# First batch normalised and turned in halves, and a new order for the last batch, in a 16-batch attention and int8 feed-forward kernel

## The chip, the cores and the metric

The kernel runs on one core of one Trainium2 chip. The metric is the device time of one execution in microseconds (us); less is better.

## What is computed

The reference makes, for 16 batches of 128 rows and 1024 columns, a state-space convolution kernel `h`, and puts one block on it:

```
h = s4d_kernel(log_dt, x, B, inv_A_real, A_imag, 1024)          # (16, 128, 1024) f32
h = h + attention(layernorm(h), wq, wk, wv, wo)                 # 32 heads of 32, causal, rotary
h = h + int8_ffn(layernorm(h), qweight, wscale, bias)           # row-wise int8 quantisation, bias
```

The int8 part takes each row's largest magnitude, divides it by 127, rounds the row to integers, multiplies by the int8 weights and scales back.

## The kernel before

There are two blocks of instructions, one after the other. The first makes `h` for all batches on TensorE in f32, stores it in DRAM (`k_dram`) and prepares three weight matrices. The second, which is what the change touches, works through the batches 0 to 15 (`LAST` is 15), each as one tile of 128 partitions by 1024 columns.

Values that go into a matmul are split in two f16 parts. ScalarE (ACT) makes the high part by a copy, GpSimd (POOL) makes the low part by a subtraction (`low`, L786), and then SyncE (SP) issues a DMA that transposes both parts into the layout that TensorE (PE) wants. So the words `_high`, `_low` and `_turned` in the names are three stages on three engines: `normed` is the normalised input (tiles `xs`, then `xt`), `queries` and `keys` (`qs`, then `qt`, `kt`), `probabilities` (`psp`, then `pt`), `outputs` (attention outputs in two halves of 512 columns: `osp`, then `ot`). `quantised_turned` transposes the rounded int8 values `q8`, which lie in the same memory as the second half of `osp`, into `q8t`.

Each batch has eight waves `w` of four heads. On PE, `scores(b, hf)` makes the scores of four waves, `weigh(b, w)` weighs the values of a wave, `projected(b, hf)` is the output projection, `ffn(b, hf)` the int8 product (as bf16). On VectorE (DVE), `maxima` masks the scores and finds row maxima, `normalise` divides by the sum, `residual`, `residual_normed`, `row_largest`, `quantise` and `ffn_out` do the second half of the block; POOL makes the inverse square root between (`inverse_root`) and adds the bias (`add_bias`). Batches overlap: the projection, the residual and the quantisation of batch i-1 stand in the waves 3 to 7 of batch i, its feed-forward product in wave 0 of batch i+1.

Each engine's order is written out by hand, as a loop over i and w with the same tests on every engine; semaphores link them. All DMAs, loads, stores and transposes, are issued by SP, in its own order. The tables `LAST_SOFTMAX` and `LAST_WEIGH` (L610, L611) say in which wave slots the softmax waves and the weighing of batch 15 are done:

```python
LAST_SOFTMAX = ((0,), (1,), (2, 3), (4,), (5, 6), (7,), (), ())
LAST_WEIGH = ((), (), (0,), (1, 2), (3,), (4, 5, 6, 7), (), ())
```

Ahead of the loop, SP issues ten loads of 512 KB (eight blocks of `wo`, L713, and two of the int8 weights, L715), then the transposition of the first batch (L674), then the load of batch 1 (L656). PE begins the block with `queries(0, 0)`, 24 matmuls of 128x512, which wait for that transposition. DVE normalises a batch by one instruction over 1024 columns (L864), ACT copies it (L1079).

Behind the loop PE does the projection of batch 15 in two parts of the contraction (`products(3, ...)` with k 0 to 3, then 4 to 7, each for both halves of the output), as the two halves of `ot` arrive, and then `ffn(14, 0)`, `ffn(14, 1)`, `ffn(15, 0)`, `ffn(15, 1)`. `outputs_high(15, 1)` writes into the second half of `osp` and so waits until batch 14's `q8` has been transposed. DVE ends with

```python
residual(LAST, 0); residual(LAST, 1)
ffn_out(LAST - 1, 0); ffn_out(LAST - 1, 1)
residual_normed(LAST); row_largest(LAST); quantise(LAST)
ffn_out(LAST, 0); ffn_out(LAST, 1)
```

## Time and profile before

| | us |
|---|---|
| median of 3 runs (lowest to highest) | 1092.33 (1090.37 to 1093.82) |
| the profiled execution | 1094.36 |
| its span, first to last instruction | 1092.5 |
| first load that the second block issues | 191.05 |
| first matmul of the second block | 209.89 |
| last weighing of the batch loop on PE (wave 7 of batch 15) starts | 1047.01 |

The profile is of one execution, so differences are taken within it, and its own time stands 2.03 us above the median of the timed runs. Times in the rows are microseconds from the span's start; in the chain of waits each row is a piece of the chain that ended last, with its start and length.

### The profile page before, as it was taken

The page shows a single profiled execution, that of the slowest core. Times are in us where ns is not written, and L with a number is a line of the kernel's source. Part 1 is how long each engine was busy: PE and PEld are TensorE (multiplying, and loading weights), DVE is VectorE, ACT ScalarE, POOL GpSimd, SP SyncE. Part 2 cuts the span into 40 slices and gives each one's busy share as a digit, 9 for nine tenths or more (in the row PEclk, how much of TensorE's full clock was granted, in tenths as well). Part 3 has the DMA queues.
Part 4 walks back from the last instruction along what each step waited for, and adds up shares of the span by engine and source line. Part 5 has one row for each costly group of instructions (what it writes and reads, how often), then busy time and mean ns, then how long its engine had stood idle before and what let it go on. Part 6 is the DMA issues. An engine that isn't in the chain of part 4 may idle for free.

```text
span 1092.5 us, 18960 instructions
## 1 busy us (share of the span) xinstructions
PE 916.0 (84%) x7117; PEld 479.4 (44%) x7136; DVE 706.5 (65%) x1308; ACT 481.2 (44%) x1053; POOL 464.7 (43%) x566
## 2 busy tenths in 40 slices
PE   1148786385779999999999999999999999999844
PEld 0017785132334544444444445444444444444411
DVE  7486785365756676767676666757676666767434
ACT  5543457266444434444354534444444444344410
POOL 5800134213445444454554554444554554444321
PEclk9979889588789999999999999999999999999968
DMA  9501222713357666474757576664747576574621
GB/s 352 201 20 59 80 76 96 231 29 59 67 111 135 126 122 126 98 155 78 154 101 142 112 135 118 120 131 101 146 100 146 114 136 122 121 131 83 136 48 49
DMA packets 334139, 127.49 MB, mean 117 GB/s; under 512 B 288736, under 2 KB 323296, under 8 KB 333792
## 3 DMA queue, kind: packets, MB, share of 16 engines
q1 hardware_dynamic: 334048, 126.28, 52.8%
q8 instruction: 57, 0.93, 0.4%
q14 instruction: 34, 0.28, 0.1%
HBM read 38.16 MB, written 16.78 MB: 50 GB/s over the span
## 4 chain that ended last, share of the span: by engine, by line
PE 63%; DVE 6%; DMA 5%; ACT 3%; POOL 2%; issue 2%; SPq 1%; ACTq 0%
PE pj L1200 53%; PE pj L1269 5%; PE sc L1249 2%; DMA xt<-xs 1%; DMA ot<-osp 1%; DVE wt L993 1%; PE ops L1261 1%; ACT pr L1116 1%; PE ops L1263 1%; PE ops L1262 1%; POOL psp L789 1%; DMA pt<-psp 1%; SPq L696 1%; DMA kt<-qs 1%; DMA q8t<-osp 1%
## 5 line engine op out<-in xcount | busy, mean ns | idle before, releaser
L1200 PE MATMUL pj<-wt,xt 128*128 128x512 f16 x2304 | 523.4, 385 | 28.6 <-DMA xt<-xs 28.0
L1200 PEld LDWEIGHTS pj<-wt,xt 128*128 128x128 f16 x2304 | 220.7, 99 | 289.4 <-DMA xt<-xs 25.3
L789 POOL TENSOR_TENSOR psp<-pr,psp 128x512 f16<-128x512 f32 x128 | 153.9, 1202 | 346.8 <-ACT psp L1120 346.8
L1116 ACT ACTIVATE pr<-sc,negmax 128x128 f32<-128x128 f32 x512 | 145.8, 369 | 317.0 <-DVE negmax L941 317.0
L1200 PE MATMUL pj<-wt,ot 128*128 128x512 f16 x768 | 176.4, 387 | 7.6 <-DMA ot<-osp 7.6
L937 DVE TENSOR_TENSOR sc<-sc,cst 128x512 f32<-128x512 f32 x128 | 88.0, 688 | 85.3 <-PE sc L1249 85.2
L1200 PEld LDWEIGHTS pj<-wt,ot 128*128 128x128 f16 x768 | 74.0, 99 | 95.7 <-issue 9.2
L939 DVE TENSOR_REDUCE negmax<-sc 128x4 f32<-128x512 f32 x128 | 88.5, 691 | 4.4
L789 POOL TENSOR_TENSOR qs<-qr,qs 128x512 f16<-128x512 f32 x64 | 73.3, 1157 | 27.2 <-ACT qs L1097 19.9
L1120 ACT ACTIVATE psp<-pr 128x512 f16<-128x512 f32 x128 | 80.6, 630 | 4.7 <-DMA pt<-psp 0.7
L150 PE MATMUL ps_m<-ring,ones 128*128 128x512 bf16 x46 | 19.8, 531 | 67.1 <-ACT ring L144 67.1
L539 PE MATMUL ps_k<-wf,fa 128*128 128x128 f32 x336 | 63.4, 292 | 14.2 <-DVE wt L442 14.2
L332 POOL TENSOR_TENSOR wt<-wt 128x512 f16<-128x512 f32 x24 | 27.8, 1160 | 107.7 <-ACT wt L473 106.3
L1261 PE MATMUL ops<-vh,pt 128*128 128x33 f16 x512 | 52.5, 179 | 19.4 <-DMA pt<-psp 12.8
L1269 PE MATMUL pj<-wf,q8t 128*128 128x512 bf16 x241 | 56.9, 388 | 11.3 <-DMA q8t<-osp 9.3
L781 POOL TENSOR_TENSOR st<-st,cst 128x1 f32<-128x1 f32 x128 | 36.8, 288 | 63.6 <-DVE st L860 56.1
L539 PE MATMUL ps_k<-wf,wt 128*128 128x128 f32 x336 | 62.5, 290 | 0.0
L539 PEld LDWEIGHTS ps_k<-wf,fa 128*128 128x128 f32 x336 | 52.5, 207 | 16.2 <-DVE wt L442 15.1
L1261 PEld LDWEIGHTS ops<-vh,pt 128*128 128x128 f16 x512 | 43.6, 96 | 35.8 <-DMA pt<-psp 18.5
L949 DVE RECIPROCAL rden<-ops 128x4 f32<-128x4 f32 x128 | 23.2, 181 | 50.1 <-PE ops L1263 50.1
L917 DVE SCALAR_TENSOR_TENSOR qr<-pj,coef,sinp 128x256 f32<-128x256 f32 x64 | 30.9, 483 | 35.2 <-ACT sinp L1085 27.9
L789 POOL TENSOR_TENSOR osp<-o,osp 128x512 f16<-128x512 f32 x32 | 37.8, 1183 | 36.1 <-ACT osp L1125 36.1
(184 smaller groups left out, 1253.6 us busy)
## 6 DMA issues: line engine op xcount, KB each, us to landing
k_dram<-kst SPq DMA_DIRECT2D x32, 256.0 KB, 2.0
kl<-k_dram SPq DMA_DIRECT2D x16, 512.0 KB, 4.3
hb<-k_dram SPq DMA_DIRECT2D x15, 512.0 KB, 4.6
out<-hb SPq DMA_DIRECT2D x15, 512.0 KB, 3.2
wt<-in_L_attn_wq SPq DMA_DIRECT2D x8, 512.0 KB, 7.1
wt<-in_L_attn_wk SPq DMA_DIRECT2D x8, 512.0 KB, 16.7
wt<-in_L_attn_wv SPq DMA_DIRECT2D x8, 512.0 KB, 15.5
wt<-in_L_attn_wo SPq DMA_DIRECT2D x6, 512.0 KB, 6.5
```

The costliest lines, as they stand in the source:

```text
L332: pool.tensor_tensor(dst[:, 1], staged(j)[:, 0:HALF], dst[:, 0], ALU.subtract).then_inc(first_low, 1)
L539: last = pe.matmul(o, f[:, q % 2, h].rearrange("p c a -> p (c a)"), m[:, q % 2, h].rearrange("p s t -> p (s t)"), start=f is fa and m is m ...
L781: pool.tensor_tensor(*step).then_inc(pch, 1)
L789: pool.tensor_tensor(out_, full, high, ALU.subtract).then_inc(done, 1)
L917: dve.scalar_tensor_tensor(out=d3[:, :, 0], in0=s3[:, :, 0], scalar=c, in1=t3[:, :, 1], op0=ALU.mult, op1=ALU.subtract)
L937: dve.tensor_tensor(s4, s4, mask.unsqueeze(1).to_broadcast([P, 4, P]), ALU.add).then_inc(masked, 1)
L939: dve.tensor_reduce(negmax[:, w], s4, AX_X, ALU.max, negate=True).then_inc(max_found, 1)
L1116: last = act.activation(pr[:, g % 2, j], sc[:, w % 4, j], ACT.Exp, bias=negmax[:, w, j:j + 1])
L1120: act.activation(psp[:, g % 2, 0], pr[:, g % 2].rearrange("p j t -> p (j t)"), ACT.Copy).then_inc(ph_rdy, 1)
L1200: last = pe.matmul(pj[:, bank], a(k), wt[:, m, k, hf, part], start=(k, n) == (0, 0), stop=(k, n) == (NA - 1, 2))
L1261: pe.matmul(oview[:, g % 2, at:at + HD + 1], pt[:, g % 2, 0, j], vh[:, h], start=True, stop=False)
L1269: last = pe.matmul(pj[:, hf], q8t[:, k], wf[:, k, hf * HALF:(hf + 1) * HALF], start=k == 0, stop=k == NA - 1)
```

## The change

Two places of the second block change.

At its head, the first batch is normalised, copied and split in two halves of 512 columns: DVE normalises half 0 and half 1 (`first_normed`), ACT copies each, DVE makes the low part of half 0 (`first_normed_low`), POOL that of half 1. SP issues four transposes (high and low of each half) instead of one, ahead of the ten weight loads, and with the load of batch 1 directly behind them. PE does `queries(0, 0)` in two parts of the contraction, one for each half.

At the end, the last batch gets another order. Softmax wave 7 moves from slot 5 to slot 4, with the first half of the outputs (copy, low part, transposition) right ahead of it; the keys' copy and low part of `(15, 1)` go ahead of softmax waves 2 and 3. The second half of the outputs goes to the query tile `qs` instead of `osp` and no longer waits for batch 14's `q8`; its low part goes ahead of `add_bias(14)` on POOL and its transposition ahead of `quantised_turned(14)` on SP. Behind the loop, `ffn(14)` and its `ffn_out` run in the order half 1, half 0; `ffn_out(14, 0)` stands behind `quantise(15)`; batch 15 is quantised and transposed in halves, `ffn(15)` is done in two parts of the contraction, and its output is stored in two halves.

```diff
-        LAST_SOFTMAX = ((0,), (1,), (2, 3), (4,), (5, 6), (7,), (), ())
+        LAST_SOFTMAX = ((0,), (1,), (2, 3), (4,), (5, 6, 7), (), (), ())
+        def output_halves(b, hf):
+            return qs[:, 0] if (b, hf) == (LAST, 1) else osp[:, hf]
+        FFN_ORDER = [(0, 1)] * NB
+        FFN_ORDER[LAST - 1] = (1, 0)
+        last_scale = coef[:, 4:5]
...
 # SP
+            def first_normed_turned(hf):
+                for part, made in enumerate((first_x_high, first_x_low[hf])):
+                    sp.wait_ge(made, hf + 1 if part == 0 else 1)
+                    sp.dma_start_transpose(xt[:, part, 4 * hf:4 * hf + 4], hs_(xs[:, part], hf)).then_inc(first_x_turned[hf], 16)
+            def last_quantised_turned(hf):
+                sp.wait_ge(last_q8[hf], 1)
+                sp.wait_ge(f_full, 2 * LAST)
+                sp.dma_start_transpose(q8t[:, 4 * hf:4 * hf + 4], hs_(q8, hf)).then_inc(last_q8_turned[hf], 16)
+            def last_stored(hf):
+                sp.wait_ge(last_out[hf], 1)
+                sp.dma_start(hs_(out[LAST], hf), hs_(stream(LAST), hf)).then_inc(stored, 16)
+            for hf in range(2):
+                first_normed_turned(hf)
+            load_kernel(1)
             for j in W_OUT:
                 sp.dma_start(out_staged(j), wo[(j % NA) * P:(j % NA + 1) * P, :]).then_inc(w_in[j], 16)
...
-            normed_turned(0)
-            load_kernel(1)
...
                     if w == 6 and i:
+                        if i == LAST:
+                            outputs_turned(LAST, 1)
                         quantised_turned(i - 1)
...
                     for softmax in softmax_in(i, w):
+                        if softmax == (LAST, 7):
+                            outputs_turned(LAST, 0)
                         probabilities_turned(*softmax)
...
-            outputs_turned(LAST, 1)
+            for hf in range(2):
+                last_quantised_turned(hf)
             store(LAST - 1)
-            quantised_turned(LAST)
-            store(LAST)
-            sp.wait_ge(stored, 16 * NB)
+            for hf in range(2):
+                last_stored(hf)
+            sp.wait_ge(stored, 16 * (NB + 1))
 # POOL (the same order on ACT with _high)
+                    if w == 2 and i == LAST:
+                        keys_low(i, 1)
                     for softmax in softmax_in(i, w):
+                        if softmax == (LAST, 7):
+                            outputs_low(LAST, 0)
                         probabilities_low(*softmax)
...
+                            if i == LAST:
+                                outputs_low(LAST, 1)
                             add_bias(i - 1)
 # DVE
+                if b == LAST:
+                    dve.wait_ge(q8_turned, 16 * LAST)
+                    for hf in range(2):
+                        linked(dve.tensor_scalar(hs_(tmp, hf), hs_(tmp, hf), quant[:, 2:3], ROUND, ALU.mult, ALU.add), 5 * b + 5 + hf)
+                        dve.tensor_scalar(hs_(q8, hf), hs_(tmp, hf), ROUND, None, ALU.subtract).then_inc(last_q8[hf], 1)
+                    return
...
-            kernel_normed(0)
+            first_normed()
+            first_normed_low()
...
-            ffn_out(LAST - 1, 0)
+            dve.tensor_copy(last_scale, quant[:, 1:2]).then_inc(coef_rdy, 1)
+            dve.wait_ge(coef_rdy, 7)
             ffn_out(LAST - 1, 1)
-            dve.wait_ge(out_rdy, LAST)
             residual_normed(LAST)
             row_largest(LAST)
             quantise(LAST)
+            ffn_out(LAST - 1, 0)
             ffn_out(LAST, 0)
             ffn_out(LAST, 1)
 # ACT, outputs_high
-                need(act, (o_turned[0], q8_turned)[hf], 16 * b)
+                if (b, hf) == (LAST, 1):
+                    act.wait_ge(q_turned, 16 * 2 * NB)
+                else:
+                    need(act, (o_turned[0], q8_turned)[hf], 16 * b)
 # PE
+                if b == 0 and hf == 0:
+                    for part, half_turned in enumerate(first_x_turned):
+                        pe.wait_ge(half_turned, 32)
+                        products(0, hf, 1 - hf, x_high_of, x_low_of, q_full, range(4 * part, 4 * part + 4))
+                    return
...
+            for hf in FFN_ORDER[LAST - 1]:
+                pe.wait_ge(op_taken, 2 * LAST + 2 - hf)
+                ffn(LAST - 1, hf)
+            for part in range(2):
+                pe.wait_ge(last_q8_turned[part], 16)
                 for hf in range(2):
+                    if part == 0:
+                        pe.wait_ge(f_taken, 2 * LAST - hf)
+                    ffn(LAST, hf, range(4 * part, 4 * part + 4))
```

`ffn_out(14, ...)` takes its scale from `last_scale`, a copy, and puts its product into the free tile `qr`, since `quant` and `tmp` belong to batch 15 by then. A batch's count in the semaphores `x_rdy`, `x_high`, `x_low` and `x_turned` is one lower than before, as batch 0 has semaphores of its own.

## Rows read from the trace of the kernel before

**Rows 1.** The page: span, and the chain's share of it by engine.

```profile
span 1092.5 us, 18960 instructions
...
PE 63%; DVE 6%; DMA 5%; ACT 3%; POOL 2%; issue 2%; SPq 1%; ACTq 0%
```

**Rows 2.** The chain that ended last, head of the second block: start, length, what.

```profile
196.48 0.82 DVE kl L864
197.32 1.06 ACT xs L1079
198.46 2.13 POOL xs L789
...
209.89 8.18 PE pj L1200 x24
...
230.13 3.10 DMA kt<-qs
```

**Rows 3.** Timeline of SP's queue at the head: start, length of the issue, what.

```profile
191.05 2.98 SPq L713 DMA_DIRECT2D wt<-in_L_attn_wo  x6
...
200.61 7.13 SPq L674 DMA_TRANSPOSE xt<-xs  x1
```

**Rows 4.** Timeline of SP's queue, two transposes back to back, batch 0.

```profile
303.85 1.28 SPq L688 DMA_TRANSPOSE kt<-qs  x1
305.23 1.28 SPq L696 DMA_TRANSPOSE pt<-psp  x1
```

**Rows 5.** DMA issues of 305 to 306.5 us, median us from issue to landing.

```profile
pt<-psp SPq DMA_TRANSPOSE x1, 3.1
```

**Rows 6.** Timeline of SP's queue, last batch.

```profile
1017.27 1.41 SPq L681 DMA_TRANSPOSE qt<-qs  x1
1020.33 1.23 SPq L688 DMA_TRANSPOSE kt<-qs  x1
...
1032.42 1.39 SPq L696 DMA_TRANSPOSE pt<-psp  x1
...
1037.76 1.23 SPq L696 DMA_TRANSPOSE pt<-psp  x1
```

**Rows 7.** The chain that ended last, from softmax wave 7 of batch 15 on.

```profile
1043.76 3.20 DMA pt<-psp
...
1047.78 0.29 DVE o L951
...
1055.65 0.64 ACT osp L1125
...
1060.66 7.75 PE pj L1200 x24
...
1074.43 0.82 DVE tmp L864
...
1077.11 1.12 DVE tmp L904
...
1082.14 5.52 PE pj L1269 x16
...
1088.47 0.69 DVE kl L962
```

**Rows 8.** Timeline of PE, first part of batch 15's projection.

```profile
1048.28 7.12 PE L1200 MATMUL pj<-wt,ot 128*128 128x512 f16 x24 [0.75 <-DMA ot<-osp]
```

**Rows 9.** Stages: length, busy us (count) of PE, PEld, DVE, ACT, POOL, clock, DMA, GB/s.

```profile
1052.00:1055.50 3.50, 3.39 (x16) 1.36 (x14) 0.49 (x1) 0.00 (x0) 0.00 (x0) 1.00 0.39 75
1060.60:1064.00 3.40, 3.34 (x8) 1.19 (x9) 0.00 (x0) 0.00 (x0) 0.00 (x0) 0.50 0.00 0
```

**Rows 10.** Timeline of POOL, end of the last inverse root.

```profile
1072.23 0.51 POOL L784 TENSOR_TENSOR st<-st 128x1 f32<-128x1 f32 x1
```

**Rows 11.** The page's DMA issues: KB each, median us to landing.

```profile
k_dram<-kst SPq DMA_DIRECT2D x32, 256.0 KB, 2.0
...
out<-hb SPq DMA_DIRECT2D x15, 512.0 KB, 3.2
```

More of the change, by code:

```diff
@@ L653, in load_kernel @@
             def load_kernel(b):
-                need(sp, x_low, b)
+                if b == 1:
+                    for half_low in first_x_low:
+                        sp.wait_ge(half_low, 1)
+                else:
+                    need(sp, x_low, b - 1)
                 sp.dma_start(kl[:].rearrange("p (a s) -> p a s", s=P), k_rows[b]).then_inc(kl_in, 16)
@@ L660, in load_residual @@
                 if b == LAST:
[L661 removed]
+                    sp.wait_ge(x_low, LAST)
                 else:
@@ L752, in _ @@
                         load_kernel(i + 2)
-                    if w == 5:
+                    if w == 5 and i < LAST:
                         outputs_turned(i, 0)
@@ L800, in outputs_low @@
             def outputs_low(b, hf):
-                low(osp[:, hf, 1], hs_(o[:].rearrange("p h d -> p (h d)"), hf), osp[:, hf, 0], o_high, 2 * b + hf + 1, o_low)
+                halves = output_halves(b, hf)
+                low(halves[:, 1], hs_(o[:].rearrange("p h d -> p (h d)"), hf), halves[:, 0], o_high, 2 * b + hf + 1, o_low)
             def probabilities_low(b, w):
@@ L832, in _ @@
                             inverse_root(i + 1, 0)
-                    if w == 2 and attends(i):
+                    if w == 2 and i < LAST:
                         keys_low(i, 1)
@@ L838, in _ @@
                         weights8(w // 2 - 2)
-                    if w == 5:
+                    if w == 5 and i < LAST:
                         outputs_low(i, 0)
@@ L1076, in normed_high @@
             def normed_high(b):
-                act.wait_ge(x_rdy, b + 1)
-                need(act, x_turned, 16 * b)
+                act.wait_ge(x_rdy, b)
+                if b == 1:
+                    for half_turned in first_x_turned:
+                        act.wait_ge(half_turned, 32)
+                else:
+                    act.wait_ge(x_turned, 16 * (b - 1))
                 act.activation(xs[:, 0], kl[:], ACT.Copy).then_inc(x_high, 1)
@@ L1148, in _ @@
             second_highs(range(2))
-            normed_high(0)
+            for hf in range(2):
+                act.wait_ge(first_x_rdy, hf + 1)
+                act.activation(hs_(xs[:, 0], hf), hs_(kl, hf), ACT.Copy).then_inc(first_x_high, 1)
             act.wait_ge(coef_rdy, 5)
@@ L1175, in _ @@
                         outputs_high(i - 1, 1)
+                    if w == 2 and i == LAST:
+                        keys_high(i, 1)
                     for softmax in softmax_in(i, w):
+                        if softmax == (LAST, 7):
+                            outputs_high(LAST, 0)
                         probabilities(*softmax)
@@ L1179, in _ @@
                         queries_high(i, 1)
-                    if w == 2 and attends(i):
+                    if w == 2 and i < LAST:
                         keys_high(i, 1)
@@ L1187, in _ @@
                         out_highs(out_tiles(w))
-                    if w == 5:
+                    if w == 5 and i < LAST:
                         outputs_high(i, 0)
@@ L1264, in weigh, with ffn @@
                 last.then_inc(pv_full, 1)
-            def ffn(b, hf):
-                pe.wait_ge(q8_turned, 16 * (b + 1))
-                for k in range(NA):
+            def ffn(b, hf, ks=range(NA)):
+                if b < LAST:
+                    pe.wait_ge(q8_turned, 16 * (b + 1))
+                for k in ks:
                     last = pe.matmul(pj[:, hf], q8t[:, k], wf[:, k, hf * HALF:(hf + 1) * HALF], start=k == 0, stop=k == NA - 1)
-                last.then_inc(f_full, 1)
+                if NA - 1 in ks:
+                    last.then_inc(f_full, 1)
             oview = ops[:].rearrange("p b k t -> p b (k t)")
```

49 lines of the change are left out of this document (29 added, 20 removed).

## The prediction

> **What bounds the kernel now.** I read the page first. TensorE (PE) holds 63% of the chain that ended last, all other engines and transfers together far less [rows 1], so what this change can gain is where PE stands idle and the chain runs over something else. Then I read the chain itself at the two places that change. At the head the reader is to see a straight line: normalise, copy, low part, transposition, and PE's first matmul at 209.89 [rows 2]. At the end the reader is to see how often the chain leaves PE: for softmax wave 7, for the second half of the outputs, for the quantisation of batch 15, for the store [rows 7]. Then came SP's queue, since every transfer goes through it in order [rows 3, 4, 6], and last the clock of stretches behind an idle PE [rows 9]. The loop between the two places is not edited, so a shift at the head should pass through it unchanged.
>
> **The head.** The old line: inverse root ready, DVE starts at 196.48, ACT 197.32, POOL 198.46, SP 200.61, landed 209.89 [rows 2, 3]. The transposition's issue alone held SP for 7.13 us, because ten loads of 512 KB, issued from 191.05 on, still lay ahead of it in the same queue [rows 3]. The new line, with each half costed at half of the whole [rows 2] and a little over: DVE half 0 until 196.9; ACT's copy until 197.55; the first transposition issued at 197.6. DVE's low part of half 0 is not in the trace; its nearest row is a 128x512 tensor-tensor operation of 0.69 us [rows 7], so it is ready at 198.25. An issue took 1.28 us and the next came 1.38 after it [rows 4]; I take 1.25 from one to the next, as the pieces are smaller: issues at 197.6, 198.85, 200.1, 201.35. POOL's low part of half 1 is ready at 199.25, so it holds nothing up.
>
> How long a transposition of 128x512 takes, no row shows. A 128x1024 one landed 3.1 us after its issue [rows 5]; the plain transfer of 256 KB landed after 2.0 [rows 11]. I take 2.7, nearer to the same kind of transfer, and keep both. Half 0 then lands at 198.85 + 2.7 = 201.55, half 1 at 204.05. PE starts at 201.6, and its first 12 matmuls at the slow pace (3.34 us for 8, so 5.0 us [rows 9]) last until 206.6, past the arrival of half 1. I leave the 8.18 us of the 24 as they are. Gain: 209.89 - 201.6 = **8.3 us**, between 7.9 and 9.0 by the landing.
>
> What was hidden before is now behind: eleven loads start at about 202.6. Before, ten loads from 191.05 kept the queue full until the held issue ended, at 207.74 [rows 3], 16.7 us; eleven take 18.4, until 221.0. Until then the queries' first transposition holds SP. The keys' transposition, which the chain needs, was issued at 230.13 [rows 2] and would now be due at 221.8. That is cover of 0.8 us. I count nothing; if the loads last longer, each microsecond past 221.8 is one lost. The weights themselves are wanted tens of microseconds later.
>
> **The last batch, up to the end of its projection.** First the keys. Their low part now precedes two softmax waves on POOL and ACT, so SP can issue their transposition as soon as it is through with the queries', at 1017.27 + 1.41 = 1018.68, and not at 1020.33 [rows 6]: 1.65 us. Softmax waves 2 and 3 wait for the keys' copy and low part instead, about as long, but their transposes stood behind the keys' on SP anyway, so I count nothing. The score matmuls, the projection of batch 14 and the weighings follow, all 1.65 earlier.
>
> Softmax wave 6's transposition was issued at 1037.76 [rows 6], when the weighing of wave 4, behind batch 14's projection on PE, had freed its buffer; now 1036.11. Before, wave 7 came a slot later, with DVE's maxima behind batch 14's second residual, and its transposition was issued at 1043.76 [rows 7]. Now its maxima precede that residual. Its f16 copy still waits for wave 5's transposition, issued at 1032.42 [rows 6], now 1030.77; with the landing, a copy and a low part (half of 1.06 and of 2.13 [rows 2]) it is ready by about 1036, so SP sets its time: wave 6 at 1036.11, the first outputs 1037.4, wave 7 at 1038.7. Landing after 3.20 [rows 7], weighing until about 1042.5.
>
> Then PE has the first part of the projection at hand, where it had to wait for the outputs until 1048.28; it took 7.12 us [rows 8], so it ends at 1049.6. For the second half of the outputs: wave 7's normalisation ended 4.31 us after the issue of its transposition (1047.78 + 0.29 - 1043.76), and from ACT's copy to PE's start were 5.01 us (1055.65 to 1060.66) [rows 7]. Without the wait for batch 14's q8 that makes 1038.7 + 4.3 + 5.0 = 1048.0, 1.6 us before PE wants it. So the two parts now join. The second part took 7.75 us behind an idle PE [rows 7], at a granted clock of 0.50, which is 1.2 GHz, for its first 8 matmuls; without such a gap 16 took 3.39 at full clock, 2.4 GHz [rows 9]. I take 24 x 0.212 = 5.1, and keep 7.75 as the other end. The projection ends at 1054.7, where it ended at 1068.4: **13.7 us**. Batch 14's quantisation now starts at about 1043 on DVE and is transposed behind the outputs; DVE idles there and its matmuls come at 1054.7, so I count nothing, with over 4 us of cover. The bias addition of 2 us on POOL has as much.
>
> **From the end of the projection on.** Call that moment T (1068.4 before).
> - DVE did both feed-forward outputs of batch 14 ahead of normalising batch 15, at T+6.0 (1074.43 [rows 7]). With one of them moved behind the quantisation, the inverse root is the last thing to wait for; it ended at 1072.74 [rows 10], T+4.3. Gain 1.65. The copied scale costs some tenths of DVE that the root hides.
> - The moved output needs DVE for 1.45 us behind the quantisation and must be read from PSUM before PE starts batch 15; by my times that is 1 us early. Nothing.
> - The first half of q8 is ready after half of the two instructions from 1077.11 on, 1.8 us together (the next piece of the chain is the transposition, about 1078.95): 0.9. Its landing takes 2.7 for 3.1: 0.4. The second half lands 1.25 later, while PE still works at the first.
> - PE's 16 matmuls took 5.52 [rows 7]; unchanged. But the halves of the output are now finished 4 matmuls apart, so DVE does their four operations on end, and ends 0.5 later behind PE than before.
> - The last store carries 256 KB: 2.0 for 3.2 [rows 11], 1.2.
>
> Sum 1.65 + 0.9 + 0.4 - 0.5 + 1.2 = **3.65 us**. Batch 14's own store now comes at about T+10, and is over before the last one.
>
> **The sum.** 8.3 + 13.7 + 3.65 = 25.6 us. Against the profiled execution, 1094.36 - 25.6 = 1068.7; that execution lay 2.0 above the median of the timed runs, so by the median 1066.7. I say 1067.
>
> **The rivals.**
> - *Transposes pay one after another.* The Trainium skill ("DMA: Bandwidth & Descriptors", section "Latency and other measured facts") gives a transfer a fixed cost of about 2 us, mainly the round trip to the target memory, and four pieces in place of one would then pay it four times. By that figure alone, an estimate, three more pieces cost 6 us at the head. As a mechanism here, from rows: each piece would start when the one before has landed, 3.1 us apart. Half 1 would land at 197.6 + 4 x 3.1 = 210.0, PE would need about 4 us more for its 12 matmuls, and the head would gain 4 instead of 8.3; at the end q8's second half would land about when PE is through the first. Time 1071. Against it: two transposes issued 1.38 us apart, and the second still landed 3.1 after its own issue [rows 4, 5], where a line would have made it nearly 5. Chance 6 in 100.
> - *The loads that moved behind.* If eleven of them hold the queue to 224 or 226 instead of 221, the keys' transposition waits 2 to 4 us: 1069 to 1071. For it: cover of only 0.8 us. Chance 10.
> - *The last batch keeps a wait that I don't see*, for instance wave 7 late through ACT's new order, or the second outputs late, so that PE idles and drops to 1.2 GHz for the second part (2.6 us) after a gap of some microseconds: about 5 lost, 1072. Chance 12.
> - *The head does not count*, as some other wait in batch 0 to 2 takes the shift: only 17.3 gained, 1075. Against it: the chain at the head runs from the transposition straight to PE [rows 2]. Chance 3.
> - *Slower: each transposition holds SP by itself.* The only transposition at this place held SP for 7.13 us [rows 3]. If that were its own cost and not the loads', four would end at 197.6 + 28.5, about 226, against 209.89 less the landing before: the head would be some 15 us later, q8 at the end 12 later, against 17.3 gained, so near 1102. It decides from about 5.5 us an issue on. Against it: 1.23 to 1.41 in all other rows [rows 4, 6]. Chance 2.
>
> **How the numbers follow.** The forecast has 67 in 100, with its own range 1063 to 1070: the landing (7.9 to 9.0), the pace of three stretches of matmuls behind idle time, each up to 2 us either way as the clock rises sooner or later, and the runs' own spread of 3.5 us. The range for 8 in 10 reaches on to the cases at 1071, 1072 and 1075, and as far below the forecast as two of the three stretches at full clock would take it: 1062 to 1075. 0.3% is 3.3 us, about what a measurement of this kernel can tell from no change. All cases but the last are beyond it, faster; I leave 2 for slower and 2 for a sum of losses that comes out even.
>
> **What would show it.** PE's first matmul of the block near 201.6, with SP's 7 us issue moved to the queries' first transposition; the keys' transposition issued near 222. Near the end (head's shift taken off): wave 7's transposition issued 5 us earlier, the 48 projection matmuls in one stretch of about 12 us with no gap at a clock that reaches 1.00 and stays; batch 15 normalised 4.4 us behind the projection; four DVE operations on end, then a short store. Wrong would be: a gap between the two parts of the projection, a wait of PE for half 1 at the head, the keys' transposition late by more than a microsecond, or a first batch that takes its old time in spite of the early start.

## The result and the profile after

The changed kernel takes 1064.64 us in the median of four runs (1064.56 to 1066.42), against 1092.34 (1090.37 to 1093.82) for the kernel before, run beside it: a ratio of 0.9761, with a 95% interval of 0.9736 to 0.9787. It is 27.7 us faster; the forecast was 1067.0, with a range of 1062 to 1075.

The page of the changed kernel, its span and the chain's share by engine (before: [rows 1]). TensorE's share of the chain is a point higher, in a shorter span; the idle places have shrunk, not the work.

```profile
span 1062.7 us, 18991 instructions
...
PE 64%; DVE 5%; DMA 5%; ACT 3%; POOL 2%; issue 2%; SPq 1%; ACTq 0%
```

The chain that ended last in the changed kernel, at the head of the second block: start, length, what (before: [rows 2]). Between the start of normalising and PE's first matmul lie 5.14 us, where there were 13.41.

```profile
193.25 0.56 DVE kl L909
193.83 0.48 ACT xs L1226
195.84 2.50 DMA xt<-xs
198.39 7.69 PE pj L1281 x24
...
218.16 3.06 DMA kt<-qs
```

The timeline of SP's queue in the changed kernel at the head (before: [rows 3]). The four transposes were issued in 5.53 us, in front of the loads. The long hold has moved to the queries' first transposition (L703) and ended at 214.76; the keys' transposition followed at 218.16, so the held issue left 3.4 us of cover.

```profile
194.49 5.53 SPq L690 DMA_TRANSPOSE xt<-xs  x4
...
209.63 5.13 SPq L703 DMA_TRANSPOSE qt<-qs  x1
```

The same queue in the last batch (before: [rows 6]). The keys go first (L710, ahead of two softmax waves); waves 5 and 6 share the row at 1018.60, the first outputs (L725) follow, and wave 7 at 1025.59 is right behind them. The second outputs (from `qs`) no longer wait for the q8 behind them.

```profile
1005.88 1.26 SPq L710 DMA_TRANSPOSE kt<-qs  x1
...
1018.60 5.53 SPq L718 DMA_TRANSPOSE pt<-psp  x2
1024.22 1.27 SPq L725 DMA_TRANSPOSE ot<-osp  x1
1025.59 1.29 SPq L718 DMA_TRANSPOSE pt<-psp  x1
...
1031.75 1.23 SPq L725 DMA_TRANSPOSE ot<-qs  x1
...
1035.33 1.23 SPq L732 DMA_TRANSPOSE q8t<-osp  x1
```

The end of the chain in the changed kernel (before: [rows 7]). Its first row is the landing of wave 5's transposition, which wave 7 waits for. One row of 48 matmuls stands where there were two parts with a wait between; the residual (L937) behind it begins the tail.

```profile
1018.60 5.01 DMA pt<-psp
...
1025.59 3.12 DMA pt<-psp
...
1029.28 12.06 PE pj L1281 x48
...
1041.37 0.76 DVE kl L937
...
1045.81 0.82 DVE tmp L909
...
1048.49 0.85 DVE tmp L962
...
1049.82 2.40 DMA q8t<-osp
1052.27 4.83 PE pj L1357 x12
...
1059.30 0.69 DVE kl L1026
```

Two stretches of the changed kernel: length, busy us (count) of PE, PEld, DVE, ACT, POOL, granted clock, DMA share, GB/s (before: [rows 9]). In the second half of the joined projection PE is at 1.00, which is 2.4 GHz; in the last product, behind its idle time, it runs at 0.50, which is 1.2 GHz.

```profile
1035.00:1041.00 6.00, 6.00 (x30) 2.70 (x29) 1.75 (x3) 0.00 (x0) 0.00 (x0) 1.00 0.23 44
1052.20:1056.00 3.80, 3.73 (x9) 1.31 (x10) 0.00 (x0) 0.00 (x0) 0.00 (x0) 0.50 0.77 177
```

To compare kernels I cut each profiled execution at the same four instructions. **Start** is where DVE begins to normalise batch 0; all before it is the first block and the statistics of batch 0, which nothing here edits. **Head** runs from there to the first scores on PE, **loop** from those to ACT's last keys-sine copy of batch 15, **last batch** from that to the end of the last projection (the second residual on DVE), **tail** from there to the end of the span. The sum leaves the first block out.

| kernel | start | head | loop | last batch | tail | sum |
|---|---|---|---|---|---|---|
| before | 196.48 | 36.89 | 780.51 | 54.56 | 24.06 | 896.02 |
| after | 193.25 | 28.10 | 779.86 | 40.16 | 21.33 | 869.45 |
| e1_old_head | 196.32 | 35.87 | 778.24 | 41.38 | 21.59 | 877.08 |
| e2_whole_first | 197.51 | 30.56 | 776.86 | 41.54 | 21.63 | 870.59 |
| e3_outputs_wait_q8 | 195.59 | 28.38 | 777.43 | 47.48 | 20.82 | 874.11 |
| e4_wave7_late | 196.68 | 27.84 | 777.73 | 44.80 | 21.65 | 872.02 |
| e5_keys_late | 199.80 | 28.63 | 777.37 | 42.73 | 21.57 | 870.30 |
| e6_whole_end | 200.53 | 28.45 | 778.79 | 41.06 | 24.87 | 873.17 |
| e7_ffn_out_ahead | 196.42 | 28.12 | 779.43 | 40.52 | 21.61 | 869.68 |
| e8_reorder | 196.06 | 27.52 | 777.64 | 41.00 | 21.18 | 867.34 |
| e9_filler | 196.82 | 27.23 | 779.39 | 39.22 | 19.34 | 865.18 |
| e10_both | 196.51 | 26.61 | 780.57 | 41.08 | 18.63 | 866.89 |
| e11_whole_end_store_late | 196.44 | 27.37 | 779.95 | 39.29 | 24.65 | 871.26 |
| e12_warm | 194.66 | 26.21 | 780.63 | 39.03 | 18.67 | 864.54 |

Of the 29.8 us between the two profiled spans, 3.2 lie in the first block and say nothing of the change. The other 26.6 are head 8.8, loop 0.65, last batch 14.4 and tail 2.7. The first block differs by up to 7 us between executions and the loop by almost 4, so the loop's 0.65 is not to be told from nothing, and small effects are read from a stage, not from the total. Each row is one profile.

### The profile page after: what moved, and what is told of

Its sections match the earlier page's. It is cut to its first block, busy times and chain, and to the rows that moved or that the text cites. A ratio compares the mean times of both kernels' runs of the same rounds, so it can differ in the third digit from the quotient of the medians.

```text
span 1062.7 us, 18991 instructions
## 1 busy us (share of the span) xinstructions
PE 912.6 (86%) x7136; PEld 477.4 (45%) x7136; DVE 707.3 (67%) x1313; ACT 481.2 (45%) x1054; POOL 463.8 (44%) x566
## 4 chain that ended last, share of the span: by engine, by line
PE 64%; DVE 5%; DMA 5%; ACT 3%; POOL 2%; issue 2%; SPq 1%; ACTq 0%
PE pj L1281 54%; PE pj L1357 5%; PE sc L1336 2%; DMA pt<-psp 2%; DMA ot<-osp 2%; DVE wt L1059 1%; ACT pr L1188 1%; PE ops L1348 1%; PE ops L1350 1%; POOL psp L828 1%; PE ops L1349 1%; DMA kt<-qs 1%; DVE negmax L1000 1%; ACT psp L1192 1%; DVE sc L998 1%
## 5 line engine op out<-in xcount | busy, mean ns | idle before, releaser
L1281 PE MATMUL pj<-wt,ot 128*128 128x512 f16 x768 | 172.8, 382 | 2.4 <-DMA ot<-osp 2.4
L1357 PE MATMUL pj<-wf,q8t 128*128 128x512 bf16 x256 | 60.2, 389 | 7.7 <-DMA q8t<-osp 7.5
L1348 PE MATMUL ops<-vh,pt 128*128 128x33 f16 x512 | 52.6, 180 | 15.9 <-DMA pt<-psp 12.6
L1002 DVE TENSOR_SCALAR negmax<-negmax 128x4 f32<-128x4 f32 x128 | 49.1, 384 | 4.4
L1350 PE MATMUL ops<-vh,pt 128*128 128x33 f16 x512 | 51.9, 178 | 0.0
```

What stands on the lines that cost most here:

```text
L1002: dve.tensor_scalar(negmax[:, w], negmax[:, w], P_BIAS, None, ALU.add).then_inc(max_taken, 1)
L1281: last = pe.matmul(pj[:, bank], a(k), wt[:, m, k, hf, part], start=(k, n) == (0, 0), stop=(k, n) == (NA - 1, 2))
L1348: pe.matmul(oview[:, g % 2, at:at + HD + 1], pt[:, g % 2, 0, j], vh[:, h], start=True, stop=False)
L1350: last = pe.matmul(oview[:, g % 2, at:at + HD + 1], pt[:, g % 2, 1, j], vh[:, h], start=False, stop=True)
L1357: last = pe.matmul(pj[:, hf], q8t[:, k], wf[:, k, hf * HALF:(hf + 1) * HALF], start=k == 0, stop=k == NA - 1)
```

## The experiments

All edits are made to the changed kernel. My theory was the prediction's: three separate gains that pass through to the end. Its rivals: that the head is absorbed later, that one of the two edits at a place does all the work, or that another wait takes over.

**The head undone (e1_old_head).** Batch 0 is again normalised, copied and turned whole, by one transposition behind the ten loads.

```diff
+            sp.dma_start_transpose(xt[:].rearrange("p r k t -> p (r k) t"),
+                                   xs[:].rearrange("p r n -> p (r n)")).then_inc(first_x_turned[0], 16)
...
-            for hf in range(2):
-                first_normed_turned(hf)
-            load_kernel(1)
             for j in W_OUT:
                 sp.dma_start(out_staged(j), wo[(j % NA) * P:(j % NA + 1) * P, :]).then_inc(w_in[j], 16)
...
+            first_normed_turned()
+            load_kernel(1)
```

> The changed kernel with the old head: the first batch in one piece, its transposition behind the ten weight loads. Theory (the head's gain passes through the loop whole and adds to the rest): from normalising to the scores of batch 0 takes 8.8 us longer than in the changed kernel, and so does the whole, 1064.6 + 8.8 = 1073.4 us. Rival (some of the head's gain is taken up by a wait further on): the head is 8.8 us longer again, but the whole by clearly less, 1065 to 1070.

Measured: 1074.4 us (1073.12 to 1078.02), ratio to before 0.9847 (0.9806 to 0.9889). The chain of waits of this kernel has the long transposition back:

```profile
200.45 8.67 DMA xt<-xs
209.17 7.76 PE pj L1275 x24
```

From normalising to PE's start are 12.85 us instead of 5.14. The head stage is 7.8 longer than after, the sum 7.6 longer; loop, last batch and tail together give back only 0.1. So the head counts in full, and the rival by which a later wait absorbs it falls.

**Order without halves (e2_whole_first).** The same whole tile, issued ahead of the loads.

```diff
+            first_normed_turned()
+            load_kernel(1)
             for j in W_OUT:
                 sp.dma_start(out_staged(j), wo[(j % NA) * P:(j % NA + 1) * P, :]).then_inc(w_in[j], 16)
```

> The changed kernel with the first batch in one piece, its transposition still ahead of the weight loads. Theory (order and halves both count): 4.1 us from the start of normalising to the issue, then 4.2 to 4.3 us until it has landed, as in the undisturbed rows of this transposition; PE starts about 8.4 us behind the start of normalising, where it is 5.1 with halves, so the whole is 3.2 us longer, 1067.9. Rival (all of the gain is the order of the loads, four pieces cost what they save): no longer than 1065.

Measured: 1069.93 us (1067.77 to 1073.86), ratio 0.9805 (0.9762 to 0.9848). The chain of this kernel at the head:

```profile
197.51 0.82 DVE kl L907
...
201.64 4.45 DMA xt<-xs
206.14 6.68 PE pj L1275 x24
```

PE starts 8.63 us behind normalising, against 13.41 before and 5.14 after. The order of the queue brings 4.8 us (4.2 by the 12.85 of e1_old_head), the halves 3.5. Of these 3.5, 1.5 are work in front of the issue, which came 4.13 us behind the start of normalising and 2.59 for the second piece of half 0, and 2.0 the landing: the whole tile landed 4.45 us after its issue, the first half of the changed kernel 2.50 after the last of its two issues, with the next piece already under way. The pieces overlap rather than queue up; the rival "transposes pay one after another" falls. The fixed cost of about 2 us of which the Trainium skill ("DMA: Bandwidth & Descriptors", section "Latency and other measured facts") speaks is not contradicted by this: landings of 2.4 to 2.6 us for a half leave room for it, but it is paid by the pieces at the same time. The stage grew only 2.5, as its 24 matmuls took 6.68 us here and 7.69 in the changed kernel.

**The second outputs wait for q8 again (e3_outputs_wait_q8).**

```diff
         def output_halves(b, hf):
-            return qs[:, 0] if (b, hf) == (LAST, 1) else osp[:, hf]
+            return osp[:, hf]
...
-                if (b, hf) == (LAST, 1):
-                    act.wait_ge(q_turned, 16 * 2 * NB)
-                else:
-                    need(act, (o_turned[0], q8_turned)[hf], 16 * b)
+                need(act, (o_turned[0], q8_turned)[hf], 16 * b)
...
+                        quantised_turned(i - 1)
                         if i == LAST:
                             outputs_turned(LAST, 1)
-                        quantised_turned(i - 1)
```

> The changed kernel, but the last outputs' second half goes to osp again and waits for batch 14's q8 to be transposed. Theory (the two parts of the last projection join only because of the free tile): the q8 lands some 8 us behind wave 7's normalisation, then copy, low part and transposition take 5 us; PE idles 5 to 6 us between the parts and the second takes 7.7 instead of 5.1: 8 to 9 us longer, 1073. Rival (the earlier softmax alone brings the gain, and the second half is in time anyway): 3 us longer at most, 1065 to 1068.

Measured: 1075.01 us (1071.52 to 1075.98), ratio 0.9851 (0.9805 to 0.9896). PE in this kernel's last projection, and ACT's copy that it waits for:

```profile
1028.38 7.18 PE L1278 MATMUL pj<-wt,ot 128*128 128x512 f16 x24
1041.27 7.57 PE L1278 MATMUL pj<-wt,ot 128*128 128x512 f16 x24 [5.71 <-DMA ot<-osp]
...
1036.29 0.63 ACT L1197 ACTIVATE osp<-o 128x512 f16<-128x512 f32 x1 [13.04 <-DMA q8t<-osp]
```

The gap of 5.71 us is back, and with it the slow second part: 7.57 us for 24 matmuls, where the joined 48 took 12.21. The last batch took 47.48 us. Two other kernels whose projection of batch 14 ran at the same pace (5.34 us for its first 24 matmuls, e9_filler and e11_whole_end_store_late) took 39.2 and 39.3. So freeing the outputs from q8 is worth 8.2 us here, the largest single edit of the last batch.

**Wave 7 a slot later (e4_wave7_late).**

```diff
-        LAST_SOFTMAX = ((0,), (1,), (2, 3), (4,), (5, 6, 7), (), (), ())
+        LAST_SOFTMAX = ((0,), (1,), (2, 3), (4,), (5, 6), (7,), (), ())
```

> The changed kernel with softmax wave 7 of the last batch in slot 5 again, behind batch 14's second residual on DVE. Theory (wave 7 sets the start of the projection): its transposition is issued 3.3 us later and all that follows with it, 1067.9. Rival (SP's queue with wave 6 and the first outputs sets the time, not the softmax): within 1 us of the changed kernel, 1064 to 1066.

Measured: 1070.86 us (1068.28 to 1075.43), ratio 0.9814 (0.9769 to 0.9859). SP's queue in this kernel:

```profile
1019.04 6.71 SPq L718 DMA_TRANSPOSE pt<-psp  x2
1029.30 1.23 SPq L725 DMA_TRANSPOSE ot<-osp  x1
1030.62 1.29 SPq L718 DMA_TRANSPOSE pt<-psp  x1
```

Counted from the last keys-sine copy, wave 7's transposition is issued at 28.37 us, against 24.38 after and 24.75 to 25.04 in e6_whole_end and e1_old_head. The last batch is 3.3 to 4.6 longer. The slot is worth about what the issue moves, 3.3 to 4.0.

**The keys behind the softmax waves (e5_keys_late).**

```diff
-                    if w == 2 and i == LAST:
-                        keys_low(i, 1)
                     for softmax in softmax_in(i, w):
                         probabilities_low(*softmax)
-                    if w == 2 and i < LAST:
+                    if w == 2:
                         keys_low(i, 1)
```

(the same for `keys_high`.)

> The changed kernel with the keys' copy and low part of the last batch behind softmax waves 2 and 3 again. Theory (the scores of the second half wait for the keys): their transposition is issued 1.7 us later, PE idles that much longer, and its next 24 matmuls take up to 1 us more for it: 1.7 to 2.7 us longer, 1066.3 to 1067.3. Rival (waves 2 and 3 come 1.7 us sooner instead, and it evens out): no change, 1064.6.

Measured: 1071.36 us (1068.61 to 1072.97), ratio 0.9797 (0.9765 to 0.9829). SP's queue and PE's second half of the scores in this kernel:

```profile
1012.25 1.23 SPq L710 DMA_TRANSPOSE kt<-qs  x1
...
1015.53 0.85 PE L1332 MATMUL sc<-kt,qt 32*128 32x128 f16 x48 [4.28 <-issue]
```

From the keys-sine copy to the keys' transposition are 6.45 us, as before, and not 4.67; the scores come 1.7 later. The last batch is 1.2 to 1.7 longer than in kernels with the same pace of batch 14's projection (41.06 to 41.54). The intervals of the two ratios overlap, so the times do not show it; in the stage it is the size expected.

**The end in whole pieces (e6_whole_end).** Batch 15 quantised, transposed, multiplied and stored undivided.

```diff
-                    for hf in range(2):
-                        linked(dve.tensor_scalar(hs_(tmp, hf), hs_(tmp, hf), quant[:, 2:3], ROUND, ALU.mult, ALU.add), 5 * b + 5 + hf)
-                        dve.tensor_scalar(hs_(q8, hf), hs_(tmp, hf), ROUND, None, ALU.subtract).then_inc(last_q8[hf], 1)
+                    linked(dve.tensor_scalar(tmp[:], tmp[:], quant[:, 2:3], ROUND, ALU.mult, ALU.add), 5 * b + 5)
+                    dve.tensor_scalar(q8, tmp[:], ROUND, None, ALU.subtract).then_inc(last_q8[0], 1)
...
+                sp.dma_start_transpose(q8t[:], q8).then_inc(last_q8_turned[0], 16)
...
+                sp.dma_start(out[LAST], stream(LAST)[:]).then_inc(stored, 16)
```

> The changed kernel with batch 15 quantised, transposed, multiplied and stored in one piece. Theory: the first matmuls come about 1.1 us later (0.5 for the quantisation, 0.6 for the landing), DVE's tail behind PE is 0.5 shorter, the store 0.6 longer: 1.2 us longer, 1065.8. Rival (the matmuls of the second half wait in line anyway and the pieces have costs of their own): no change, or a little faster, 1064 to 1064.6.

Measured: 1069.36 us (1068.18 to 1075.55), ratio 0.9796 (0.976 to 0.9831). The tail is 24.87 us, 3.5 more than after and more than any theory had. SP's issue and PE's last product in this kernel:

```profile
1057.82 1.23 SPq L738 DMA_TRANSPOSE q8t<-osp  x1
...
1062.60 6.23 PE L1354 MATMUL pj<-wf,q8t 128*128 128x512 bf16 x16 [10.35 <-DMA q8t<-osp]
```

The transposition took 4.7 us from issue to landing. The kernel before had 3.17 from the issue of the same transposition to PE's start, and it had no store of batch 14 right behind it. So the next guess was that store; e11_whole_end_store_late tests it, and points to another cause for 1.7 of the 3.5.

**Who moved the normalisation (e7_ffn_out_ahead).** At the end DVE does both outputs of batch 14 ahead of normalising batch 15 again, but the new order of the halves stays.

```diff
             ffn_out(LAST - 1, 1)
+            ffn_out(LAST - 1, 0)
             residual_normed(LAST)
             row_largest(LAST)
             quantise(LAST)
-            ffn_out(LAST - 1, 0)
```

> The changed kernel with the second output of batch 14 ahead of normalising batch 15 again, in the new order of the halves. Read in the profile, from the end of the projection to the normalisation: 4.5 us in the changed kernel. Theory A, as the prediction put it (moving this output is what gains): 5.9 to 6.1. Theory B (the new order of the halves, with PE starting batch 14's product without a wait, is what gains most, and the inverse root hides the output but for some tenths): 4.9.

Measured: 1067.95 us, one run. DVE in this kernel: residual, the moved output, normalisation.

```profile
1044.49 0.75 DVE L937 SCALAR_TENSOR_TENSOR kl<-pj,coef,kl 128x512 f32<-128x512 f32 x1 [1.04 <-PE pj L1281]
...
1047.94 0.75 DVE L1021 SCALAR_TENSOR_TENSOR qr<-pj,coef,wsc 128x512 f32<-128x512 f32 x1 [0.18 <-PE pj L1357]
...
1049.35 0.80 DVE L909 TENSOR_SCALAR tmp<-kl,st 128x1024 f32<-128x1024 f32 x1
```

Normalisation begins 4.86 us behind the projection's end, against 6.0 before and 4.44 after. So only 0.42 of the 1.55 come from moving an output behind the quantisation, and the 1.13 that are left are put down to the order (half 1 first), by difference, as no run undoes the order alone. What it does shows on PE. In the kernel before, half 0 of batch 14's product waited for the second residual:

```profile
1069.48 3.40 PE L1269 MATMUL pj<-wf,q8t 128*128 128x512 bf16 x15 [1.07 <-DVE kl L882]
```

With half 1 first PE goes straight on from the projection (at 1041.17 in the changed kernel), and both outputs nearly fit beside the inverse root. The rival had it.

**Three small moves (e8_reorder).** The bias addition waits until q8 is made; the first outputs' transposition and the residual's load go behind wave 7's transposition.

```diff
             inverse_root(LAST, 1)
+            pool.wait_ge(last_q8[1], 1)
             add_bias(LAST)
...
-                    if w == 3 and i == LAST:
+                    if w == 5 and i == LAST:
+                        outputs_turned(LAST, 0)
                         load_residual(LAST)
...
-                        if softmax == (LAST, 7):
-                            outputs_turned(LAST, 0)
                         probabilities_turned(*softmax)
```

> The changed kernel with three more moves: the last bias addition on POOL waits for the last q8, batch 15's residual load goes behind the transposes of waves 5 to 7, and wave 7's transposition ahead of the first outputs'. Theory A: DVE's first quantising instruction (0.84 us beside POOL's addition, 0.48 for its twin) no longer waits for POOL, 0.36 less; wave 5's transposition lands in 3.1 instead of 5.0 us without a load ahead of it, and wave 7 follows 1.3 us sooner, 0.6 less before the projection starts: 1 us less, 1063.6. Rival (the first outputs' transposition, now last, sets the start, and the quantising instruction is slow by itself): no change.

Measured: 1065.57 us (1063.8 to 1068.33), ratio 0.9752 (0.9725 to 0.9779), the same as after. DVE and PE in this kernel:

```profile
1049.34 0.49 DVE L962 TENSOR_SCALAR tmp<-tmp,quant 128x512 f32<-128x512 f32 x1
...
1029.30 12.89 PE L1281 MATMUL pj<-wt,ot 128*128 128x512 f16 x48 [0.77 <-DMA ot<-osp]
```

The bias part holds: the first half of the quantisation takes 0.49 us and not 0.84, and q8 goes out 0.36 sooner. The transposes' part mostly does not: wave 5's transposition landed in 3.7 us instead of 5.0 and wave 7 is issued 1.0 sooner, but PE now waits 0.77 for the outputs that went behind it. The last batch takes 41.00; kernels with the same pace of batch 14's projection took 41.06 to 41.54, so half a microsecond at most.

**A warm clock, first try (e9_filler).** Matmuls whose product nobody reads, on weights that are already there, before PE's first work at the head and before the last product.

```diff
+            def filler(n):
+                for _ in range(n):
+                    pe.matmul(sc[:, 0].rearrange("p c t -> p (c t)"), wt[:, 0, 0, 0, 0, 0:P], wt[:, 0, 0, 0, 0], start=True, stop=True)
...
+            filler(28)
             queries(0, 0)
...
+            filler(32)
             for part in range(2):
                 pe.wait_ge(last_q8_turned[part], 16)
```

> The changed kernel with matmuls that compute nothing that is used: 28 while PE waits for the first batch, 32 while it waits for batch 15's q8. Theory (what is left in these two places is TensorE's clock, which was granted at 0.50 behind the idle time): the 24 first matmuls take 5.2 instead of 7.7 us, the 16 last 3.5 instead of 5.7, and the whole is 4 to 4.5 us less, 1060.4. Rival (the clock doesn't rise for them, or they end too late and delay the real ones): no gain, 1064 to 1066.

Measured: 1063.84 us (1062.22 to 1066.28), ratio 0.9742 (0.9718 to 0.9766). At the end it does what was expected: the last 16 matmuls take 3.63 us instead of 5.68, the tail 19.34 instead of 21.33. At the head little: the fillers ended early, and by the windows of this kernel the clock was back at 0.50 when the real work began, after a gap of 2.7 us. In the times the 0.8 us to the changed kernel are not to be told from nothing; the sum of the stages is 4.3 us below after.

```profile
199.30:201.90 2.60, 0.00 (x0) 0.00 (x0) 2.47 (x4) 1.86 (x3) 0.49 (x1) 0.94 0.51 104
202.00:204.00 2.00, 2.00 (x5) 0.68 (x6) 1.87 (x3) 1.29 (x2) 0.00 (x0) 0.50 0.41 82
```

**Both together (e10_both).** The edits of e8_reorder and e9_filler in one.

```diff
+            filler(28)
             queries(0, 0)
...
             inverse_root(LAST, 1)
+            pool.wait_ge(last_q8[1], 1)
             add_bias(LAST)
```

> The matmuls that are not used and the three moves (last bias late, residual load late, wave 7 ahead of the first outputs) together. Theory (they touch different waits and add): 1059.4. Rival (the moves gain nothing): as with the matmuls alone, 1060.4.

Measured: 1064.39 us (1060.16 to 1067.95), ratio 0.9744 (0.9717 to 0.977). The tail is 18.63, so the two gains there (0.36 and 2.0) add up, with 0.3 more. At the head the clock was at 1.00 this time, behind a gap of 3.0 us, and the 24 matmuls took 5.68:

```profile
202.00:204.00 2.00, 2.00 (x11) 0.88 (x9) 1.64 (x3) 0.99 (x2) 0.00 (x0) 1.00 0.63 129
```

The last batch gives back what that wins, 41.08 against 39.22 in e9_filler. Of these 1.86 us, 1.69 are the first 24 matmuls of batch 14's projection, which took 7.03 us here and 5.34 there, and neither edit touches them. The total is not to be told from e9_filler's.

**Whole pieces, batch 14's store held back (e11_whole_end_store_late).** As e6_whole_end, and the store waits until the transposition has landed.

```diff
             last_quantised_turned()
+            sp.wait_ge(last_q8_turned[0], 16)
             store(LAST - 1)
```

> The kernel with the whole end (batch 15 quantised, transposed, multiplied and stored in one piece), and batch 14's store held back until the q8 transposition has landed. With the store right behind it that transposition took 4.8 us from issue to PE's start. Theory (the store, issued 1.4 us behind it, slows it): about 3.1 us again, and PE starts batch 15's product 12.1 us behind the end of the projection, not 13.8. Rival (a whole transposition at this place takes that long by itself): 4.8 us and 13.8 again.

Measured: 1069.59 us, one run; tail 24.65, PE's last product again 13.74 us behind the projection's end. The DMA view of this kernel from 1053 to 1057 us, by queue and by issue:

```profile
q8 instruction: 1, 0.02, 1.5%
...
q8t<-osp SPq DMA_TRANSPOSE x1, 4.7
```

The transposition still took 4.7 us with the store out of the way, so my guess falls. The window shows one more thing: a packet of the instruction queue (0.02 MB) beside the transposition. The fourteen profiles say that it matters. In six of them such a packet began while batch 15's q8 was in flight (the second half, or the whole in e6_whole_end and here), and that landing took 3.73 to 4.74 us; in the other eight a second half took 2.42 to 2.44, and the whole of the kernel before 3.04. In the same profiles 644 transposes of the f16 pairs (128x1024 in all) had no load or store beside them and no other transposition ahead: of the 558 without such a packet two took over 3.7 us, of the 86 with one 50, and where it began 2.0 to 2.8 us into the flight the median was 4.7. No run moves the packet on purpose, so this is a count and not a test, but the store is not needed to explain the 4.7. Without the 1.7 us that it cost, the end in whole pieces would be some 1.8 us behind the changed kernel and not 3.5, an estimate from 4.74, 3.04 and the two tails; 1.2 were expected.

**Warm throughout (e12_warm).** More fillers at the head, some between the last weighings, and e8_reorder's late bias, without its other two moves.

```diff
+            filler(38)
             queries(0, 0)
...
                     for weighed in weighed_in(i, w):
                         weigh(*weighed)
+                        if weighed in ((LAST, 5), (LAST, 6)):
+                            filler(9)
...
+            filler(32)
             for part in range(2):
                 pe.wait_ge(last_q8_turned[part], 16)
...
             inverse_root(LAST, 1)
+            pool.wait_ge(last_q8[1], 1)
             add_bias(LAST)
```

> The changed kernel with matmuls that compute nothing that is used in four places: 38 ahead of the first batch (28 ended 2.7 us too soon), 9 each behind waves 5 and 6 of the last batch, 32 ahead of batch 15's product; and the last bias addition on POOL held until q8 is made. Theory (TensorE's clock is what is left there): the 24 first matmuls take 5.2 us, the 48 of the last projection 10.3 where they took 12.2 to 13.1, the 16 last 3.6; from the start of normalising batch 0 to the end some 6 us less than in the changed kernel, 863.5 where it was 869.4, and the median near 1059. Rival (the clock falls again in the waits that stay, or the added matmuls delay the weighing): 866 to 869, as in the run with fewer of them.

Measured: 1060.47 us (1057.8 to 1062.57, six runs), ratio 0.9718 (0.9692 to 0.9744). PE in this kernel, both parts of the last projection and the last product:

```profile
1029.42 5.34 PE L1282 MATMUL pj<-wt,ot 128*128 128x512 f16 x24
1035.13 5.35 PE L1282 MATMUL pj<-wt,ot 128*128 128x512 f16 x24 [0.37 <-DMA ot<-qs]
...
1051.07 3.63 PE L1358 MATMUL pj<-wf,q8t 128*128 128x512 bf16 x16 [0.22 <-DMA q8t<-osp]
```

All three stretches now run at full pace: the first 24 matmuls took 5.49 us, the 48 took 11.06 instead of 12.21, 0.37 of it a wait, and the last 16 took 3.63. The sum of the stages is 4.9 us below after, the median 4.2 below. It is the fastest version that I ran: its slowest run (1062.57) lies below the fastest of the changed kernel (1064.56), though the two did not run side by side and the intervals of their ratios overlap a little.

## Why the prediction was right, step by step

**The head** was right in size and cause. Predicted 8.3 us from PE's start, measured 8.27; e1_old_head shows that it all arrives, e2_whole_first that somewhat more of it is the order than the halves. The landing was 2.50, below the 2.7 that I took, and the issue ahead of it came 0.2 later than I had it, so the two offset each other. The cover behind the loads was 3.4 us and not 0.8: I had the eleven loads hold the queue until 221.0, and the held issue ended at 214.76. The start of normalising was 3.2 earlier in that execution, which is half of the difference. Most of the rest is a reading of mine: I took the hold to last until the loads are through, but it ended 2.9 us ahead of the last one's landing (217.69), where it had ended 0.3 ahead before. So the rival about the loads had less for it than I gave.

**The last batch** came out at 14.4 for 13.7. Counted from the last keys-sine copy, the scores came 1.76 earlier (predicted 1.65), wave 6's issue 2.19 (1.65), wave 7's 5.50 (5.05), the projection's start 6.49 (5.8). The 48 matmuls joined and took 12.21 us (predicted 7.1 and 5.1). The excess is mostly the projection of batch 14, whose first 24 matmuls took 5.69 instead of 6.71; that varies between 5.34 and 7.03 over the kernels, and from 5.34 to 6.87 among those that keep the changed kernel's last batch, so it is luck and no part of the edits. One step held by less than I thought: SP was to set wave 7's time, with the copy and low part ready 2.7 us ahead of it. Wave 5's transposition, which they wait for, landed in 5.01 us where I took about 3, and the low part was ready at 1025.56, as SP came free (1025.50). e3_outputs_wait_q8, e4_wave7_late and e5_keys_late show the three edits one by one: 8.2, 3.3 to 4.6, and 1.2 to 1.7.

**From the end of the projection on** the sum was 2.73, and I had 3.65. By terms, predicted and measured: normalisation earlier 1.65 and 1.55; first half of q8 0.9 and 0.53; landing 0.4 and 0.72; four DVE operations on end -0.5 and -0.70 (0.16 of it PE's 16 matmuls, 5.68 for 5.52); store 1.2 and 0.63. Three of these steps were at fault.
- The 1.65 has the right size under the wrong name. "With one of them moved behind the quantisation" was to give it; e7_ffn_out_ahead shows that the move gives 0.42 and leaves 1.13 for the order of the halves. I did not ask when PE has which half ready.
- The half of the quantisation was costed at half of the whole, 0.9, but it runs beside POOL's bias addition, and there an operation that takes 0.48 us alone takes 0.84. The 1.12 of rows 7 that I halved held the same wait (the same operation over 1024 columns takes 0.75 alone), and a wait is not halved: the whole ended 0.55 us behind the addition's end, the half 0.28.
- The store's 2.0 was right and the 3.2 was not. That 3.2 is the median of the fifteen stores of the earlier batches; the last one landed in 2.6 before, and the last of the two halves in 2.0 now, so 0.6 was to be had and not 1.2. The two kernels' last stores (before, then after), KB each and median us from issue to landing:

```profile
out<-kl SPq DMA_DIRECT2D x1, 512.0 KB, 2.6
...
out<-kl SPq DMA_DIRECT2D x2, 256.0 KB, 2.0
```

**The total.** By stages 25.9 us came in the head, the last batch and the tail, and I had 25.6. So near a sum is in part luck: the head stage gave 0.5 more and the last batch 0.7 more, both mostly by the pace of 24 matmuls, and the tail 0.9 less. The median fell by 27.7. The 3.2 us of the first block that the two profiled spans differ by besides are none of the prediction's.

## What to carry to other kernels

A transposition that the critical engine waits for belongs in front of bulk loads in its queue, and cutting it in halves pays again, as the pieces overlapped here; the loads may go behind as long as the next wait on the same queue comes later than their end. Where two producers feed one accumulation, look for a buffer that ties the second to unrelated work: removing that tie pays twice, once for the wait and once for the clock that falls during it. Where PE must stand idle a few microseconds ahead of a stretch that sets the end, matmuls that nobody reads can keep its pace up (16 matmuls in 3.63 us instead of 5.68), if they end close to the real ones.

## What the runs showed that I had not expected

**The first block spreads most.** From the span's start to the second block's start it took between 193.25 and 200.53 us in fourteen profiles, though nothing in it was edited. It goes with the granted clock, whose mean from 0 to 186 us was 0.94 in the changed kernel (193.25), 0.90 in the two that came last (e5_keys_late 199.80, e6_whole_end 200.53) and 0.91 to 0.93 in the others; no run sets the clock on purpose.

**DVE waits for POOL.** The timeline of DVE and POOL in the changed kernel, around the quantisation of batch 15:

```profile
1046.71 2.35 POOL L809 TENSOR_TENSOR kl<-kl,bia 128x1024 f32<-128x1024 f32 x1 [0.93 <-DVE tmp L909]
...
1048.49 0.84 DVE L962 TENSOR_SCALAR tmp<-tmp,quant 128x512 f32<-128x512 f32 x1
...
1049.71 0.48 DVE L962 TENSOR_SCALAR tmp<-tmp,quant 128x512 f32<-128x512 f32 x1
```

The same instruction takes 0.84 us while POOL's addition runs, and 0.48 behind it; with the addition moved away (e8_reorder) the first one takes 0.49. That is what the Trainium skill ("SBUF — State Buffer", section "SBUF: two separate sides") says of the port pair that GpSimd shares with such DVE operations as use it: whoever starts first has it for the whole instruction, and the other is blocked. The trace agrees: DVE's instruction began 0.56 us ahead of the addition's end (1049.05) and ended 0.28 behind it. How far ahead it begins makes no difference: over 1024 columns the same operation took 1.11 us when it began 0.56 ahead and 2.17 when it began 1.6 ahead, and ended 0.55 behind the addition's end both times. Both lags are 0.2 us less than the operations take alone (0.48 and 0.75), so not quite all of an operation is held back.

**The clock behind a gap is not one rule here.** It had fallen to 0.50 after 2.7 us without a matmul in e9_filler and was at 1.00 behind 3.0 us without one in e10_both. So a forecast of a stretch behind idle time needs both paces as its bounds: 24 matmuls of 128x512 took from 5.34 to 8.24 us in these profiles.
